# Seven GRU cells of a graph network: scores and edge gates as one 194-column product

## The edit

For cells 1 to 7 (`TOGETHER`: six whole rows and a half row) the score weights are put beside the edge weights, and one product of 194 columns for each group gives the edge gates (192) and the scores (2). These products go in four rounds of two groups ahead of the softmax: two rounds before the sign products of the visit that the scores followed, two behind them. ScalarE copies each round to SBUF. Softmax reads the scores from these copies; the gate product keeps only its 448 columns, VectorE empties 448 instead of 512 and then adds the edge parts. The sums are turned one set of adjacency products later. Near the end, the keeping of row 6's sign sums moves ahead of the layer norm of cell 5, and its root moves back.

```diff
+        w_both = later[:, 23 * D:26 * D + 2]
...
+            def edge_bank(k):
+                return mid[:, HALF:SB] if k in (0, 3) else mid[:, 0:HALF]
...
+            def edges_and_scores(u, k):
+                p, g0, g1 = CELLS[u]
+                r = LAST_ROWS[p][0]
+                if k == 0:
+                    pe.wait_ge(sp_made, SIGN_ROWS.index((5, p)) + 1)
+                    pe.wait_ge(gates_read, gates_before(u))
+                    pe.wait_ge(late_loaded, 16 * LATE_LOADS)
+                    pe.wait_ge(score_placed, 1)
+                if k == 2:
+                    pe.wait_ge(edges_kept, rounds_before(u) + 2)
+                for j in range(2):
+                    g = g0 + 2 * k + j
+                    last = nc.tensor.matmul(edge_bank(k)[:, j * 4 * D:j * 4 * D + EDGE], ST[:, r, g * P:g * P + P], w_both,
+                                            start=True, stop=True)
+                last.then_inc(edges_scored, 1)
             def turn_last_sums(u):
                 p, g0, g1 = CELLS[u]
+                if u in TOGETHER:
+                    pe.wait_ge(edges_kept, rounds_before(u + 1))
...
             def rest_gates(g, into, first):
                 nc.tensor.matmul(into[:, D:8 * D], ET[:, g, :], w_rest,
-                                 start=False, stop=True, skip_group_check=True).then_inc(gates_made, 1)
+                                 start=first, stop=True, skip_group_check=True).then_inc(gates_made, 1)
...
-                    edge_gates(u, g, gate_bank(u, g))
-                    rest_gates(g, gate_bank(u, g))
+                    if u not in TOGETHER:
+                        edge_gates(u, g, gate_bank(u, g))
+                    rest_gates(g, gate_bank(u, g), u in TOGETHER)
...
+                        for u, at in enumerate(CELL_AT):
+                            if u in TOGETHER and done == at - 1:
+                                edges_and_scores(u, 0)
+                                edges_and_scores(u, 1)
+                            if u in TOGETHER and done == at:
+                                turn_last_sums(u)
                         if p == LAST_CELL and first:
-                            cell_scores(LAST_BUT_ONE)
-                            turn_last_sums(LAST_BUT_ONE)
+                            edges_and_scores(LAST_BUT_ONE, 0)
+                            edges_and_scores(LAST_BUT_ONE, 1)
                         sign_sums_may_begin(p, first)
                         for q in range(Q):
                             last_sign_product(vis, p, q, first)
+                        if p == LAST_CELL and first:
+                            turn_last_sums(LAST_BUT_ONE)
                     done += 1
...
-                        if done == at:
+                        if done == at and u in TOGETHER:
+                            edges_and_scores(u, 2)
+                            edges_and_scores(u, 3)
+                        elif done == at:
                             cell_scores(u)
                             turn_last_sums(u)
...
+            def keep_edges(u, k):
+                act.wait_ge(edges_scored, rounds_before(u) + k + 1)
+                nc.scalar.copy(edge_parts[k // 2][:, k % 2 * 2:k % 2 * 2 + 2, :],
+                               edge_bank(k).rearrange("p (j c) -> p j c", j=2)[:, :, 0:EDGE]).then_inc(edges_kept, 1)
...
+                            if u == LAST_BUT_ONE - 2 and (done, q) == (at + 3, 1):
+                                cell_sqrt(u)
+                            if u in TOGETHER and (done, q) == (at - 1, 3):
+                                keep_edges(u, 0)
+                                keep_edges(u, 1)
+                            if u in TOGETHER and (done, q) == (at, 0):
+                                keep_edges(u, 2)
+                                keep_edges(u, 3)
...
-                        if done == at + 2:
+                        if done == at + 2 and u != LAST_BUT_ONE - 2:
                             cell_sqrt(u)
...
+                if u in TOGETHER:
+                    wait(edges_kept, rounds_before(u + 1))
+                    for g in range(mine.start, mine.stop, 4):
+                        raw = edge_parts[g // 4][:, :, 3 * D:EDGE].rearrange("p g n -> p n g")
+                        ts(fs[:, 0:2, g:g + 4], raw, SLOPE, None, ALU.mult)
+                        tt(ee[:, 0:2, g:g + 4], fs[:, 0:2, g:g + 4], raw, ALU.max)
...
-                    tt(gates[:, g, :, :].rearrange("p n c -> p (n c)"),
-                       gate_bank(u, g), bias, ALU.add).then_inc(gates_read, 1)
+                    tt(gates[:, g, :, :].rearrange("p n c -> p (n c)")[:, c:8 * D],
+                       gate_bank(u, g)[:, c:8 * D], bias[:, c:8 * D], ALU.add).then_inc(gates_read, 1)
+                if u in TOGETHER:
+                    for g in range(g0, g1, 4):
+                        edge, mine = edge_parts[g // 4], gates[:, g:g + 4, 0, :]
+                        tt(mine[:, :, 0:D], edge[:, :, 0:D], bias[:, 0:D].unsqueeze(1).to_broadcast([P, 4, D]), ALU.add)
+                        last = tt(mine[:, :, D:3 * D], mine[:, :, D:3 * D], edge[:, :, D:3 * D], ALU.add)
+                    last.then_inc(edges_added, 1)
...
-                    if c == cols[-1] and p < LAST_CELL:
+                    if c == cols[-1] and p < LAST_CELL and p != LAST_CELL - 2:
                         end_row(p)
...
                             cells(u)
+                            if u == LAST_BUT_ONE - 2:
+
+                                end_row(LAST_CELL - 2)
+                            spread(u)
                             finish(u)
```

More of the change, by code:

```diff
@@ L61 @@
 LAST_BUT_ONE = LAST_CELL - 1
+TOGETHER = range(1, LAST_CELL)
 FIRST_ALONE = [(4, 6), (6, 7), (5, 7), (4, 7)]
@@ L304, in build @@
         w_edge = later[:, 23 * D:26 * D]
-        b2_sb = later[:, 26 * D:27 * D]
-        neg_seen = later[:, 27 * D:31 * D]
+        w_both = later[:, 23 * D:26 * D + 2]
+        b2_sb = later[:, 27 * D:28 * D]
+        neg_seen = later[:, 28 * D:32 * D]
         wide_tmp = sb("wide_tmp", [P, SB])
-        cnt_sb = sb("cnt_sb", [P, HALF])
-        x_stage = sb("x_stage", [P, HALF])
+        cnt_and_x = sb("cnt_and_x", [P, SB])
+        cnt_sb = cnt_and_x[:, 0:HALF]
+        x_stage = cnt_and_x[:, HALF:SB]
+        EDGE = 3 * D + 2
+        edge_parts = [h[:, 0:4 * EDGE].rearrange("p (g c) -> p g c", g=4) for h in
+                      (ring[:, LATE_SLOT:LATE_SLOT + 2, :, :].rearrange("p s k i -> p (s k i)")[:, 3 * HALF:5 * HALF],
+                       cnt_and_x)]
         bias_state = x_stage[:, :].rearrange("p (n c) -> p n c", n=2)
@@ L439, in build @@
         gates_read = sem("gates_read")
+        score_placed = sem("score_placed")
+        edges_scored = sem("edges_scored")
+        edges_kept = sem("edges_kept")
+        edges_added = sem("edges_added")
         last_left_kept = sem("last_left_kept")
@@ L479, in pair_bank, with rounds_before @@
             return pair_sums[PAIR_ROWS.index((sweep, row)) % 2]
+        def rounds_before(u):
+            return sum((CELLS[b][2] - CELLS[b][1]) // 2 for b in TOGETHER if b < u)
+        def edge_bank(k):
+            return mid[:, HALF:SB] if k in (0, 3) else mid[:, 0:HALF]
         def gates_before(u):
@@ L945, in edge_gates, with rest_gates @@
                                  start=True, stop=False, skip_group_check=True)
-            def rest_gates(g, into):
+            def rest_gates(g, into, first):
                 nc.tensor.matmul(into[:, D:8 * D], ET[:, g, :], w_rest,
-                                 start=False, stop=True, skip_group_check=True).then_inc(gates_made, 1)
+                                 start=first, stop=True, skip_group_check=True).then_inc(gates_made, 1)
             def cell_inputs(u):
@@ L1239, in cell_resets @@
                 act.wait_ge(gates_read, gates_before(u + 1))
+                if u in TOGETHER:
+                    act.wait_ge(edges_added, u)
                 nc.scalar.activation(gates[:, g0:g1, :, D:3 * D], gates[:, g0:g1, :, D:3 * D], ACT.Tanh, scale=0.5)\
@@ L1267, in _ @@
                                 cell_tanh(u)
+                            if u == LAST_BUT_ONE - 2 and (done, q) == (at + 3, 1):
[6 more added lines that the diff above has]
+                                keep_edges(u, 3)
+                        if (vis, q) == (IN_SWEEP[5][-4], 3):
+                            keep_edges(LAST_BUT_ONE, 0)
+                            keep_edges(LAST_BUT_ONE, 1)
                         if (vis, q) == (IN_SWEEP[5][-3], 0):
@@ L1372, in biases @@
                     tt(mine, mine, bias_state[:, n, :], ALU.add)
+                step(V.tensor_copy, w_both[:, 3 * D:EDGE], score_w[:, :]).then_inc(score_placed, 1)
             def ask_degrees(r):
@@ L1615, in shift_scores @@
                 mine, own = nodes(u)
-                raw = mid[:, HALF:HALF + 2 * G].rearrange("p (g n) -> p n g", n=2)[:, :, mine]
                 f, e, x = fs[:, :, mine], ee[:, :, mine], ex[:, :, mine]
```

(24 more changed lines are left out.)

## The program it belongs to

```python
node_support = concat([(A > 0) @ h, (A < 0) @ h], axis=1)
edge_output = gru_cell(node_support, h, w_ih_e, w_hh_e, ...)
# gat: scores from the same sums (hw = h @ W, so sign sums of hw are sums of h times W)
e_plus  = leaky_relu(concat([h_plus, h_minus], 1) @ a)
e_minus = leaky_relu(concat([h_minus, h_plus], 1) @ a)
edge_support = softmax(where(A > 0, e_plus, where(A < 0, e_minus, NEG_INF))) * A @ hw
node_output = gru_cell(edge_support, h, w_ih_n, w_hh_n, ...)
x = layernorm(x + d_edge * edge_output + d_node * node_output)
```

## The kernel as it stood

| | |
|---|---|
| median of 3 runs | 2548.2 us (2542.09 to 2548.55) |
| profiled execution: its own time | 2544.17 us |
| its span | 2542.4 us |
| PE (TensorE) busy over the span | 2325.8 us (91%) |
| ACT (ScalarE) busy | 1578.5 us (62%) |
| DVE (VectorE) busy | 1083.2 us (43%) |
| chain that ended last, by engine | PE 74%, DMA 14%, DVE 6%, ACT 4% |
| 2100 to 2500 us: PE busy in each 50 us | 48.67 to 50.00 us |

### Profiler output for the unedited kernel

One profiled execution on the slowest core, in us unless ns is written; L12 is line 12 of the kernel. 1 busy time (PEld: TensorE's weight loads), 2 busy tenths in 40 slices (PEclk: granted clock), 3 DMA queues, 4 the chain that ended last, 5 costly groups with the idle time before them and its releaser, 6 DMA issues.

```text
span 2542.4 us, 24595 instructions
## 1 busy us (share of the span) xinstructions
PE 2325.8 (91%) x8926; PEld 944.2 (37%) x8926; DVE 1083.2 (43%) x1289; ACT 1578.5 (62%) x1200; POOL 105.2 (4%) x189
## 2 busy tenths in 40 slices
PE   2456787899999999999999999999999999999997
PEld 0112222233344443344444434444444434444443
DVE  7899999899531102221111032211201034345454
ACT  6777777777665573966774704444434466666665
POOL 1000000000100000000000031000000020000000
PEclk9967888899999999999999999999999999999999
DMA  9999999999999899999898789776676587887884
GB/s 400 421 421 421 421 421 413 414 416 421 407 421 376 312 362 371 421 409 368 331 327 314 267 344 384 275 254 233 233 260 234 192 344 307 303 304 292 302 304 149
DMA packets 140688, 862.36 MB, mean 339 GB/s; under 512 B 22432, under 2 KB 22592, under 8 KB 40208
## 3 DMA queue, kind: packets, MB, share of 16 engines
q1 hardware_dynamic: 139792, 859.89, 87.0%
q0 software_dynamic: 768, 0.82, 0.1%
HBM read 858.55 MB, written 2.10 MB: 339 GB/s over the span
## 4 chain that ended last, share of the span: by engine, by line
PE 74%; DMA 14%; DVE 6%; ACT 4%; issue 1%; SPq 0%; DVEq 0%; POOL 0%; ACTq 0%; POOLq 0%
PE odd L698 21%; PE even L698 19%; DMA ring<-in_adj_t 14%; PE even L676 8%; PE mid L676 6%; PE tail L676 5%; DVE ring L1325 5%; PE tail L735 4%; ACT signs L1116 2%; PE mid L948 2%; PE odd L735 2%; PE even L685 1%; PE odd L716 1%; ACT signs L1127 1%; PE mid L728 1%
## 5 line engine op out<-in xcount | busy, mean ns | idle before, releaser
L1116 ACT ACTIVATE signs<-ring 128x2048 fp8e4<-128x2048 f32 x512 | 958.5, 1904 | 362.9 <-PE tail L735 161.8
L1325 DVE TENSOR_TENSOR ring<-ring 128x2048 f32<-128x2048 f32 (+3 forms) x317 | 616.4, 1944 | 57.2 <-DMA ring<-in_adj_t 29.7
L698 PE MATMUL odd<-ring,X 128*128 128x512 f32 x1216 | 526.4, 593 | 0.0
L1127 ACT ACTIVATE signs<-ring 128x2048 f16<-128x2048 f32 x256 | 488.7, 1909 | 19.6 <-issue 1.1
L698 PE MATMUL even<-ring,X 128*128 128x512 f32 x1152 | 498.8, 593 | 0.0
L676 PE MATMUL even<-ring,X 128*64 128x512 f32 x1472 | 352.8, 620 | 0.0
L698 PEld LDWEIGHTS odd<-ring,X 128*128 128x128 f32 x1216 | 230.3, 190 | 286.7 <-issue 284.7
L698 PEld LDWEIGHTS even<-ring,X 128*128 128x128 f32 x1152 | 218.0, 190 | 271.4 <-issue 269.9
L716 PE MATMUL odd<-signs,ones 128*32 128x512 fp8e4 x1024 | 122.0, 473 | 182.0 <-ACT signs L1116 181.8
L1325 DVE TENSOR_TENSOR ring<-odd,ring 64x512 f32<-64x512 f32 (+1 forms) x11 | 7.0, 639 | 500.5 <-PE odd L698 500.4
L676 PE MATMUL mid<-ring,X 128*64 128x512 f32 x896 | 217.4, 619 | 2.3 <-POOL ring L641 1.6
(11 more groups left out here) (188 smaller groups left out, 1214.8 us busy)
## 6 DMA issues: line engine op xcount, KB each, us to landing
ring<-in_adj_t SPq DMA_DIRECT2D x784, 1024.0 KB, 9.1
ring<-in_adj_t SPq DMA_DIRECT2D x64, 512.0 KB, 6.6
x_stage<-in_x SPq DMA_DIRECT2D x8, 256.0 KB, 12.2
out_y<-X SPq DMA_DIRECT2D x7, 256.0 KB, 7.9
out_y<-X SPq DMA_DIRECT2D x2, 128.0 KB, 2.1
x_stage<-in_bhhe POOLq DMA_DIRECT2D x1, 96.0 KB, 6.4
x_stage<-in_bhhn POOLq DMA_DIRECT2D x1, 96.0 KB, 8.0
ring<-in_bihe POOLq DMA_DIRECT2D x1, 64.0 KB, 6.1
```

What stands on the lines that cost most here:

```text
L698: last = nc.tensor.matmul(into[:, h * HALF:h * HALF + HALF], X[:, k_tile + kk, :], src[:, kk, h * HALF:h * HALF + HALF], start=first and k ...
L1116: nc.scalar.activation(signs[:, (SIGN_NO[t] - 1) % SIGN_SLOTS, :, :], ring[:, SLOT[t], :, :], ACT.Sign, saturate=False)\
L1127: nc.scalar.activation(scanned[:, n % 2, :, :], ring[:, SLOT[t], :, :], ACT.Relu, scale=-1.0, accum_out=neg_seen[:, n:n + 1]).then_inc(act ...
L1325: return do(*operands, **options)
```

## Expected

TensorE was taken to bound the last sweep. Six whole cells at about +0.9 us, less 0.5 for the half cell, plus perhaps 1 or 2 for cell 5's root, were summed to +4 to +6: 2552 us, range 2541 to 2562.

## Measured

New time over old: 1.0037, so close to no change.

| | before | after |
|---|---|---|
| median of 8 runs | 2547.98 us (2541.16 to 2549.49) | 2555.62 us (2552.04 to 2558.28) |
| ratio, 95% interval | | 1.0037 (1.0028 to 1.0045) |
| span of the profiled execution | 2542.4 us | 2554.2 us |

What follows compares the result with a forecast made beforehand.

Steps and rivals of the forecast that it cites:

- TensorE sets the pace there: Last sweep, 2100 to 2500 us: TensorE is busy 48.7 to 50.0 of every 50 us, so its queue and waits decide.
- TensorE's own work falls by 0.6 us a cell: Whole cell: scores' 1.71 us go, gates save about 1.6, eight products of 194 columns add 2.6 to 2.8.
- The two gate banks bind: Gates without the 192 columns: VectorE's emptying of two banks sets the pace, 1.75 us for two groups, 0.88 each.
- The late turn leaves VectorE's way to EH uncovered: Ahead of each transpose: 3.6 us of sign products cover VectorE's 4.8 to 5.1, so TensorE waits 1.2 to 1.5.
- The copies of the first two rounds: Edge-gate and score products in whole cells: TensorE perhaps waits 0.3 us for the copies of these rounds.
- the later root of cell 5: Near the end: the root, moved back, may hold up signs once, for 1 or 2 us.
- six times 0.9 less 0.5: Cells 1 to 7: six whole cells cost about +0.9 us each, and the half cell gives 0.5 back.
- "same": Whole kernel: the outcome that its time stays the same, chance 0.52; no limits given.
- "slower": Whole kernel: the outcome that the change makes it slower, chance 0.31; no limits given.
- The other side: Gates at 0.75 us and EH in time: each cell saves 1.7 us, kernel about 2537 us; faster had chance 0.17.

## Afterwards

### Why the forecast held in its time and missed in its causes

The change made the kernel slower by 0.37% (ratio 1.0037, 1.0028 to 1.0045; 2547.98 to 2555.62 us) by two waits of TensorE, which outweigh what it saves TensorE. Waiting ahead of the transposes costs 10.3 us in six cells: with the turn put nearly back alone the kernel took 2545.57 us, 1.0008 times the kernel before, and the kernel before with a late turn alone took 2553.9 us, 1.0035 times. Waiting for signs behind VectorE's additions costs 8.3 us in six cells (6.9, and 1.4 for the sixth) and about 1.2 in the half cell: without the additions, which leaves the edge gates out, the kernel took 2542.81 us, 0.999 times. Without both it took 2533.27, 0.9958 times. ScalarE's four copies a cell stayed in each of these variants of the changed kernel; they explain at most 1 us in six cells of the first wait, which is left with the turn put back, and none of the second.

- *TensorE sets the pace there, so its own work and waits make the sum.* Right. The stages of TensorE from cell 0's transposes to cell 6's gates account for 8.28 us of the 11.8 by which the span grew, the rest of the program for 2.25, and 1.27 arose ahead of the first changed cell.
- *TensorE's own work falls by 0.6 us a cell.* Nearly right. Gates fell by 1.90 us a cell (1.6 was forecast), scores with edge gates rose by 1.16 (0.9 to 1.1). The two gate banks bind, as was said, and not the 448 columns: 0.85 us a group against 0.88 forecast, and not 0.75. By the Trainium skill, "VectorE: DVE Perf Modes" (the section on the TRN2 errata), a float32 addition of N columns takes (N+151)/0.96 ns, so 624 ns for 448 as an estimate; the trace agrees, at 625 ns, with one operand in PSUM.
- *The late turn leaves VectorE's way to EH uncovered, 1.2 to 1.5 us a cell.* Right in mechanism, sized low: 1.71 us a cell (31.06 less 20.79, by six). It is 1.55 us in four cells, 1.90 in cell 5, where VectorE stood idle once for 0.42, and 2.16 in cell 2, where several of VectorE's operations took longer, one of them 0.96 us instead of 0.69.
- *The copies of the first two rounds cost 0.3 us, and the later root of cell 5 once 1 or 2 us.* Neither was seen. The rounds follow the signs without a wait of note, and the sign products behind cell 5's root take 4.04 us where they took 4.91 before.
- *What the sum left out* is the step that failed: it followed the softmax to the transposes, and not the gates to the tangent. VectorE's additions had no place in it. They stand between the last gate and ScalarE's tangent, 2.5 us, and ScalarE's queue carries that delay to the signs. The tangent starts 2.55 us later against the gates (3.47 less 0.92), and the sign products grew by 1.38 us a cell (6.89 in five): about 1.2 us had been to spare. Against that, signs ahead of the scores waited 0.47 us a cell less, which was not forecast either; half of the edge products, 1.4 us, now stand ahead of them.

Forecast were +4 to +6 us; the medians moved by 7.6 and the span by 11.8. (The forecast's own terms, six times 0.9 less 0.5 and then 1 or 2 once, come to 4.9 without that last term and 5.9 to 6.9 with it.) That the time lay inside the range of 2541 to 2562 is in part luck: the missing term, 9.5 us, is larger than the whole forecast change, and the range held because it was wide, because costs of about 3 us that were forecast did not come (the copies and the root) and because 2.8 us fell away ahead of the scores, which was not forecast either. The forecast gave 0.52 to "same" and 0.31 to "slower" without saying where the one ends; the measured change is small, but its interval leaves out 1.

The other side, 2537 us if the gates went at 0.75 us and no wait arose, had a true core: with both waits away the kernel took 2533.27 us, 0.42% under the kernel before, though the gates still took 0.85 us. That kernel leaves the edge gates out; what one takes that keeps them and has neither wait is not shown.

### What to carry to other kernels

When work moves from the bounding engine to one that is half idle, price the moved work by where it stands in the chain back to the bounding engine, and not by how busy its engine is: 2.5 us on VectorE, ahead of one wait of ScalarE, cost TensorE 1.38 us in each of the six whole cells. When an operation is moved later, list what must happen between it and its consumer and what now covers that: here 3.5 us of sign products had to cover 5 us of VectorE. One part of a change put on the old kernel alone shows its price at once.

### What the runs showed of the hardware

The granted clock of TensorE fell now and then for a few microseconds. After, behind the 2.01 us wait of cell 2, it was 0.57 over 2218.50 to 2222.00, so mostly at the lower of the two levels (1.2 GHz), and the adjacency products there took 8.71 us instead of 7.02. Columns of this answer: stretch, its length, busy us of PE, PEld, DVE, ACT and POOL, granted clock, DMA share, GB/s.

```profile
2218.50:2222.00 3.50, 3.50 (x11) 1.15 (x12) 0.00 (x0) 3.40 (x3) 0.00 (x0) 0.57 0.11 44
2222.00:2224.00 2.00, 2.00 (x10) 0.57 (x8) 0.00 (x0) 1.22 (x1) 0.00 (x0) 0.90 0.53 131
2224.00:2227.20 3.20, 3.20 (x16) 0.86 (x12) 0.00 (x0) 0.00 (x0) 0.00 (x0) 1.00 0.98 384
```

The kernel before had two such stretches among cells 1 to 6, at the end of the two-column scores, where the engine was busy throughout (0.66 over 2199.50 to 2202.50); most of the 2.06 us by which the turn looks cheaper after comes from them. Waits of 1.40 to 1.75 us ahead of the transposes of other cells brought no fall (granted clock 1.00 behind those of cells 1, 3, 4, 5 and 6). Nor is a wait of 2 us enough by itself: in the kernel before with a late turn, 2.00 us of waiting ahead of cell 2's transposes brought none (1.00 over 2217 to 2224), and its two falls came right behind the scores of cells 3 and 5 (0.50 over 2259.77 to 2263.00). What starts one was not tried; each costs some 1.6 us, a fifth of the 7.6 us between the medians.

A column of a float32 product costs about four times a column of a sign product: 448 columns take 0.75 us in the kernel before (from 2227.47, their first record, to 2228.22, the next product), 1.67 ns a column, against 0.43 for the sign products (3.55 us for 16 products of 512). The Trainium skill, "FP8 and Floating Point Precision" (TensorE Precision Notes), has four passes for true float32, and the trace agrees. So the 194-column product saved no columns of the edge gates: they moved, and their 2.87 us a cell stand beside 1.72 of scores that went.
